# Node stage of a graph network: every second residual add on GpSimd, statistics one group later

## The diff under test

For groups of odd index GpSimd adds x to c2 instead of VectorE. GpSimd does so after it has issued the gathers of the group six later, and waits there for that c2. VectorE's step takes the statistics of group g - 3 (before, g - 2) and the normalization of g - 4 (before, g - 3); the square root and the right part of the normalization on ScalarE follow one group later as well. c2 has four buffers instead of two, y has still six. The tail has four steps without a new group instead of three. The semaphore for y is split in two, one for even and one for odd groups.

```diff
--- before.py
+++ after.py
@@ -56,6 +56,7 @@
 AHEAD = 18
 XS = 28
 RING = 6
+ADD_AFTER = 6
 LEFT = 3
 SLOPE = 0.01
 EPS = 1e-5
@@ -945,7 +946,7 @@
             x_cols = [sb(f"x_cols{n}", [D, U, P]) for n in range(AHEAD)]
             c1 = [sb(f"c1_{n}", [D + 1, U, P]) for n in range(2)]
             biased = [sb(f"biased{n}", [D, U, P]) for n in range(2)]
-            c2 = [sb(f"c2_{n}", [P, U, D]) for n in range(2)]
+            c2 = [sb(f"c2_{n}", [P, U, D]) for n in range(4)]
             y = [sb(f"y{n}", [P, U, D]) for n in range(RING)]
             result = [sb(f"result{n}", [P, U, D]) for n in range(RING)]
             stats = [sb(f"stats{n}", [P, U, 6]) for n in range(2)]
@@ -964,12 +965,26 @@
             pre1_ready, c1_ready = sem("pre1_ready"), sem("c1_ready")
             biased_ready, scaled_ready = sem("biased_ready"), sem("scaled_ready")
             pre2_ready, c2_ready = sem("pre2_ready"), sem("c2_ready")
-            y_ready, stats_ready, var_ready = sem("y_ready"), sem("stats_ready"), sem("var_ready")
+            y_ready = [sem(f"y_ready{n}") for n in range(2)]
+            stats_ready, var_ready = sem("stats_ready"), sem("var_ready")
             std_ready, rstd_ready = sem("std_ready"), sem("rstd_ready")
             shift_ready = sem("shift_ready")
             left_ready, right_ready = sem("left_ready"), sem("right_ready")
             result_stored = [sem(f"result_stored{n}") for n in range(RING)]
             block = phase.enter_context(nc.Block())
+
+            def add_x(engine, ops, g):
+
+                engine.wait_ge(c2_ready, g.index + 1)
+                if g.back(RING):
+                    engine.wait_ge(left_ready, g.index - RING + 1)
+                    engine.wait_ge(right_ready, g.index - RING + 1)
+                ops.tensor_tensor(y[g.index % RING][0:g.parts, :, :], c2[g.quad][0:g.parts, :, :],
+                                  xs[g.index % XS][0:g.parts, :, :], ALU.add).then_inc(y_ready[g.pair], 1)
+
+            def wait_for_y(engine, g):
+
+                engine.wait_ge(y_ready[g.pair], g.pair_round + 1)
 
             @block.sync
             def _(sp):
@@ -977,7 +992,7 @@
                     if g.back(SLOTS):
                         sp.wait_ge(x_loaded[g.slot], g.round * 16)
                     if g.back(XS):
-                        sp.wait_ge(y_ready, g.index - XS + 1)
+                        wait_for_y(sp, g.back(XS))
                     sp.dma_start(xs[g.index % XS][0:g.parts, :, :], group_rows(x, g)).then_inc(x_loaded[g.slot], 16)
                     if g.back(XS + 3):
                         store(g.back(XS + 3))
@@ -1009,6 +1024,8 @@
                             bass.IndirectOffsetOnAxis(ap=pair_first[0:g.parts, g.index * PAIRS + h:g.index * PAIRS + h + 1],
                                                       axis=0),
                         ).then_inc(gathered[g.slot], 16)
+                    if g.back(ADD_AFTER) and g.back(ADD_AFTER).pair == 1:
+                        add_x(pool, nc.gpsimd, g.back(ADD_AFTER))
 
                 pool.wait_ge(patch_ready, 2)
                 for n in range(4):
@@ -1021,6 +1038,9 @@
                                              patch[:, :], None).then_inc(patched, 16)
                 pool.wait_ge(patched, 32)
                 each_group(body)
+                for j in range(GROUPS - ADD_AFTER, GROUPS):
+                    if j % 2 == 1:
+                        add_x(pool, nc.gpsimd, Group(j))
 
             @block.tensor
             def _(pe):
@@ -1089,21 +1109,12 @@
                 def lower(g):
 
                     dve.wait_ge(scaled_ready, g.index + 1)
-                    v.scalar_tensor_tensor(out=c2[g.pair][0:g.parts, :, :], in0=pre2[g.index % 3][0:g.parts, :, :],
-                                           scalar=1.0, in1=c2[g.pair][0:g.parts, :, :],
+                    v.scalar_tensor_tensor(out=c2[g.quad][0:g.parts, :, :], in0=pre2[g.index % 3][0:g.parts, :, :],
+                                           scalar=1.0, in1=c2[g.quad][0:g.parts, :, :],
                                            op0=ALU.mult, op1=ALU.max).then_inc(c2_ready, 1)
 
-                def add_x(g):
-
-                    dve.wait_ge(c2_ready, g.index + 1)
-                    if g.back(RING):
-                        dve.wait_ge(left_ready, g.index - RING + 1)
-                        dve.wait_ge(right_ready, g.index - RING + 1)
-                    v.tensor_tensor(y[g.index % RING][0:g.parts, :, :], c2[g.pair][0:g.parts, :, :],
-                                    xs[g.index % XS][0:g.parts, :, :], ALU.add).then_inc(y_ready, 1)
-
                 def take_stats(g):
-                    dve.wait_ge(y_ready, g.index + 1)
+                    wait_for_y(dve, g)
                     for u in range(U):
                         last = v.bn_stats(stats[g.pair][0:g.parts, u, :], y[g.index % RING][0:g.parts, u, :])
                     last.then_inc(stats_ready, 1)
@@ -1141,34 +1152,33 @@
                                                rstd[g.index % RING][0:g.parts, u:u + 1], ALU.subtract, ALU.mult)
                     last.then_inc(left_ready, 1)
 
-                def step(new, middle, old):
-
-                    if middle:
-                        lower(middle)
-                        add_x(middle)
-                    if old:
-                        invert(old)
-                    if middle:
-                        take_stats(middle)
-                    if old:
-                        shift_means(old)
-                        normalize_left(old)
+                def step(new, third, fourth, fifth):
+
+                    if third:
+                        lower(third)
+                        if third.pair == 0:
+                            add_x(dve, v, third)
+                    if fifth:
+                        invert(fifth)
+                    if fourth:
+                        take_stats(fourth)
+                    if fifth:
+                        shift_means(fifth)
+                        normalize_left(fifth)
                     if new:
                         leak1(new)
-                    if middle:
-                        moments(middle)
+                    if fourth:
+                        moments(fourth)
 
                 def body(g):
-                    step(g, g.back(2), g.back(3))
+                    step(g, g.back(2), g.back(3), g.back(4))
 
                 v.memset(eps[:, :], EPS).then_inc(const_ready, 1)
                 for n in range(2):
                     v.memset(c1[n][D:D + 1, :, :], 1.0).then_inc(const_ready, 1)
                 each_group(body)
-                before_last, last = Group(GROUPS - 2), Group(GROUPS - 1)
-                step(None, before_last, Group(GROUPS - 3))
-                step(None, last, before_last)
-                step(None, None, last)
+                for j in range(GROUPS, GROUPS + 4):
+                    step(None, *(Group(j - n) if j - n < GROUPS else None for n in (2, 3, 4)))
 
             @block.scalar
             def _(act):
@@ -1198,9 +1208,9 @@
 
                 def scale(g):
                     act.wait_ge(pre2_ready, g.index + 1)
-                    if g.back(2):
-                        act.wait_ge(y_ready, g.index - 1)
-                    s.activation(c2[g.pair][0:g.parts, :, :], pre2[g.index % 3][0:g.parts, :, :], ACT.Copy,
+                    if g.back(4):
+                        wait_for_y(act, g.back(4))
+                    s.activation(c2[g.quad][0:g.parts, :, :], pre2[g.index % 3][0:g.parts, :, :], ACT.Copy,
                                  scale=SLOPE).then_inc(scaled_ready, 1)
 
                 def root(g):
@@ -1225,13 +1235,13 @@
                 def body(g):
                     if g.back(2):
                         scale(g.back(2))
-                    if g.back(3):
-                        root(g.back(3))
+                    if g.back(4):
+                        root(g.back(4))
                     if g.on(2):
                         clear_empty(g.on(2))
                     bias(g)
-                    if g.back(4):
-                        normalize_right(g.back(4))
+                    if g.back(5):
+                        normalize_right(g.back(5))
                     if g.on(AHEAD):
                         x_copy(g.on(AHEAD))
 
@@ -1242,13 +1252,12 @@
                 clear_empty(Group(1))
                 each_group(body)
                 scale(Group(GROUPS - 2))
-                root(Group(GROUPS - 3))
-                normalize_right(Group(GROUPS - 4))
+                root(Group(GROUPS - 4))
+                normalize_right(Group(GROUPS - 5))
                 scale(Group(GROUPS - 1))
-                root(Group(GROUPS - 2))
-                normalize_right(Group(GROUPS - 3))
-                root(Group(GROUPS - 1))
-                normalize_right(Group(GROUPS - 2))
+                for j in range(GROUPS - 3, GROUPS):
+                    root(Group(j))
+                    normalize_right(Group(j - 1))
```

## What the kernel has to compute

```python
def _egnn_conv(x, src, dst, edge_attr, W_msg, W_edge, W_root, b):
    msg = x[src] @ W_msg + edge_attr @ W_edge
    agg = jax.ops.segment_max(msg, dst, num_segments=x.shape[0])
    agg = jnp.where(jnp.isneginf(agg), 0.0, agg)
    return agg + x @ W_root + b

c1 = leaky_relu(_egnn_conv(x, src, dst, edge_attr, W1_msg, W1_edge, W1_root, b1))
c2 = leaky_relu(_egnn_conv(c1, src, dst, edge_attr, W2_msg, W2_edge, W2_root, b2))
y = x + c2
out = (y - mean(y)) / sqrt(var(y) + 1e-5)      # over the 96 features, all float32
```

## The kernel as it stood

| | |
|---|---|
| median of three runs | 1418.21 us (1416.85 to 1418.58) |
| the profiled execution, its own time | 1418.56 us |
| its span in the profile | 1416.4 us |
| node stage: first gather, first leaky ReLU of VectorE | 1045.8 us, 1057.3 us |
| VectorE busy, whole span | 1164.3 us (82%) |
| ScalarE busy, whole span | 744.4 us (53%) |
| TensorE busy, whole span | 1115.0 us (79%) |
| GpSimd busy, whole span | 947.0 us (67%) |

### One profiled run, no edit

How to read it: one execution, slowest core, us unless ns; L and a number is a source line. 1 busy time by engine, 2 the same in 40 slices (tenths; PEclk the granted TensorE clock), 3 DMA queues, 4 the chain that set the end, 5 groups by cost and what they waited for, 6 DMA issues and landing times.

```text
span 1416.4 us, 22538 instructions
## 1 busy us (share of the span) xinstructions
PE 1115.0 (79%) x6096; PEld 714.9 (50%) x6096; DVE 1164.3 (82%) x3369; ACT 744.4 (53%) x1669; POOL 947.0 (67%) x999
## 2 busy tenths in 40 slices
PE   3777777775877748788778778887669999999986
PEld 1444444443665535455445445554346666666653
DVE  4699899997986847877777878887509999999999
ACT  1222222222655524444444434443259999999986
POOL 7777777777777757777777777777447555555540
PEclk9799999998999979999999989999779999999998
DMA  7556566564776657777787778777568877777541
GB/s 160 160 152 166 154 160 163 163 175 109 231 212 188 184 143 206 237 223 236 219 237 232 224 203 245 227 231 215 165 199 234 241 221 220 220 218 217 178 146 65
DMA packets 228096, 275.49 MB, mean 194 GB/s; under 512 B 95551, under 2 KB 168519, under 8 KB 227972
## 3 DMA queue, kind: packets, MB, share of 16 engines
q1 hardware_dynamic: 146602, 113.44, 27.2%
q0 software_dynamic: 38176, 77.02, 24.8%
q10 hardware_dynamic: 43194, 83.59, 15.8%
HBM read 171.09 MB, written 102.82 MB: 193 GB/s over the span
## 4 chain that ended last, share of the span: by engine, by line
DVE 24%; POOL 13%; DMA 9%; issue 8%; PE 7%; ACT 1%; ACTq 0%; SPq 0%; POOLq 0%; DVEq 0%
POOL item_b L765 13%; DMA item_b<-near,index_b 6%; DVE c L1085 5%; DVE result L1138 4%; DVE stats L1108 4%; DVE y L1102 4%; DVE c L1092 3%; PE messages_b L792 2%; DVE mean_var L1116 2%; PE picked L207 2%; PE pre_b L782 2%; PE pre_b L778 1%; PE rows_tb L800 1%; DMA patch<-both,patch_from 1%; DMA feat_b<-src_side 1%
## 5 line engine op out<-in xcount | busy, mean ns | idle before, releaser
L398 POOL DMA_INDIRECT item<-in_x,src_all x392 | 382.1, 975 | 121.8 <-issue 118.5
L765 POOL DMA_INDIRECT item_b<-near,index_b x392 | 370.6, 945 | 131.1 <-issue 108.5
L1006 POOL DMA_INDIRECT item_n<-both,pair_first x196 | 186.8, 953 | 148.3 <-ACT item_n L1180 101.3
L226 DVE TENSOR_TENSOR_SCAN messages_b<-bars,messages_b 96x512 f32<-96x512 bf16 x98 | 125.8, 1284 | 97.6 <-PE messages_b L792 96.2
L226 DVE TENSOR_TENSOR_SCAN messages<-bars,messages 96x512 f32<-96x512 bf16 x98 | 125.9, 1285 | 72.9 <-issue 47.4
L207 PE MATMUL picked<-high,src_hot 128*128 128x196 bf16 x784 | 165.7, 262 | 12.8 <-DVE unused L215 12.7
L207 PE MATMUL picked<-low,src_hot 128*128 128x196 bf16 x784 | 164.2, 261 | 0.0
L913 ACT ACTIVATE lower_b<-pre_b,bias_low 96x512 f32<-96x512 f32 x98 | 66.9, 682 | 179.2 <-PE pre_b L782 177.7
L455 PE MATMUL hist<-cols_hot,rows_hot 125*128 125x392 bf16 x400 | 106.7, 396 | 58.3 <-DVE cols_hot L545 58.3
L1180 ACT ACTIVATE item_n<-item_n,filled 128x192 f32<-128x192 f32 x392 | 144.7, 440 | 10.7 <-DMA item_n<-both,pair_first 10.7
L215 DVE SCALAR_TENSOR_TENSOR unused<-iota,src_col,picked 128x196 bf16<-128x196 int16 x392 | 143.4, 401 | 0.0
(11 more groups left out here) (141 smaller groups left out, 2229.5 us busy)
## 6 DMA issues: line engine op xcount, KB each, us to landing
both<-rows_both ACTq DMA_DIRECT2D x97, 384.0 KB
src_side<-feat ACTq DMA_DIRECT2D x97, 256.0 KB, 2.6
feat_b<-src_side SPq DMA_DIRECT2D x97, 256.0 KB, 4.5
near<-rows_both ACTq DMA_DIRECT2D x97, 192.0 KB
rows_both<-near SPq DMA_DIRECT2D x97, 192.0 KB, 3.7
xs<-in_x SPq DMA_DIRECT2D x97, 192.0 KB, 3.6
out<-result SPq DMA_DIRECT2D x97, 192.0 KB, 3.4
src_row<-src_rows SPq DMA_DIRECT2D x98, 128.0 KB
```

Of the source, the lines that this page charges most:

```text
L226: return nc.vector.tensor_tensor_scan(found, bars[:, bass.ds(g.start, g.width)], found, first, ALU.add, ALU.max)
L398: p.indirect_dma_start(item[g.slot][0:g.parts, u, 0:D], None, x[:, :], bass.IndirectOffsetOnAxis(ap=src_all[0:g.parts, g.index * U + u:g.i ...
L765: nc.gpsimd.indirect_dma_start(item[g.slot][0:g.parts, u, :], None, near[:, :], bass.IndirectOffsetOnAxis(ap=index[g.slot][0:g.parts, u:u ...
L1006: nc.gpsimd.indirect_dma_start(item[g.index % ITEMS][0:g.parts, 2 * h:2 * h + 2, :].rearrange("p u d -> p (u d)"), None, both[:, :], bass. ...
```

## Forecast, written ahead of the run

The prediction took VectorE to set the pace, busy 39.60 of 40 us. Shorter steps were to save 8 to 10 us and the tail to cost 1 to 2, about 7 us less in sum: 1411 us, range 1402 to 1425.

## On the chip

The kernel needs nearly the same time, 0.39% less.

| | before | after |
|---|---|---|
| median of eight runs | 1417.62 us (1415.15 to 1419.09) | 1411.17 us (1409.52 to 1414.93) |
| ratio, with its 95% interval | | 0.9961 (0.9949 to 0.9973) |
| span of the profiled execution | 1416.4 us | 1409.1 us |
| first gather of the node stage | 1045.8 us | 1042.9 us |
| from there to the end of the span | 370.6 us | 366.3 us |

A forecast was written before the change was run, and what follows sets the result against it.

The forecast's parts named there:

- the term that left the steps with the add as long as they were: Steps where VectorE still adds x: predicted unchanged in length, 0 us gained or lost, as no slack is carried across a step.
- tie to ScalarE's bias: ScalarE's bias ends 0.33 us before VectorE takes it up: a step without the add shortens by 0.33 us at most.
- the running part: 48 steps without the add, each 0.16 to 0.2 us shorter: 8 to 10 us less.
- the longer tail: End of the node stage: one step more, estimated to cost 1 to 2 us.
- The way to the slower side: GpSimd's add takes 2 us or more or holds up VectorE's accesses: about 1432 us; chance of slower 0.25.

## Looking back

### Why the time was right and the reason was not

The forecast was 1411 us, the kernel took 1411.17 us. Range and direction held, but the forecast put the gain down to the add that VectorE no longer does, and for most groups that was wrong. That the two times meet so closely is luck: the node stage has its whole gain of 4.3 us without GpSimd's adds, from the statistics taken a group later and the four buffers of c2.

**What bounds the stage.** The forecast took VectorE for the engine that sets the pace, as it was busy 39.60 of 40 us. The main cause of the measured time is another: in both kernels the pace of most groups is set by a loop over two steps, and the add was taken out of a step that is not in it. In the kernel before, ScalarE's step from the square root to the scaled copy of the second layer (3.50 us) is followed by VectorE's step from the maximum to the moments (3.74 us), 7.24 us for two groups; after the change it is 7.12 us, and the step of VectorE in it is the one that still has the add. Moving ScalarE's copy of the columns out of that stretch of its order, with no work removed, brought the kernel before from 3.618 to 3.530 us a group and to a ratio of 0.9954 (0.9936 to 0.9971), as much as the whole change. About two thirds of those 0.09 us a group is the wait for the scaled copy; the rest is a normalization that, with the move, no longer took 0.07 us longer in nearly every second step. VectorE's busy time was 39.62 of 40 us with the move too: without it, a wait of 0.08 us in every second step hid under the overlapping ends of its instructions. VectorE's own time for a group is that 3.530 us, as it also is without the move in the last groups (3.527 us), for which ScalarE copies no columns.

**Where the gain was to come from.** The forecast had the steps without the add 0.16 to 0.2 us shorter and the others unchanged, as no slack is carried across a step. Measured for groups 11 to 71 were 3.35 us without and 3.77 us with the add, from 3.62 on average: minus 0.27 and plus 0.15 us. So what failed in the forecast is the term that left the steps with the add as long as they were, and with it the add as the source of the gain. The slack is not carried, but the loss is: a step that ends early meets the scaled copy of ScalarE, which comes no earlier, and the step behind it waits. With VectorE doing all adds again, and the rest of the change kept, the pace stayed at 3.559 to 3.562 us, the same as with GpSimd's adds, and the node stage was 366.4 to 366.9 us long, against 366.3 us for the change and 370.6 us before (one trace of each kernel, two of the change). The adds on GpSimd are worth 0.06 us a group in the last groups, which copy no columns and where the loop does not bind (3.412 against 3.469 us). There the forecast's tie to ScalarE's bias holds: the step without the add is 3.35 us long, as its leaky ReLU waits for the bias, and the step with it stays at 3.47 us, so an add taken away saves 0.12 us, somewhat less than the 0.16 to 0.2 us forecast. Most of that goes back into the tail, which was 0.4 to 0.8 us longer with GpSimd's adds than with all adds on VectorE.

**What paid instead.** The loop became 0.12 us shorter, of 7.24, in the step that keeps the add. About half is the statistics taken a group later: they start 0.03 us sooner after the reciprocal, and the normalization starts 0.02 to 0.03 us sooner after them; the kernel with that part of the change alone, and two buffers of c2 as before, took 3.587 us a group instead of 3.618, and 368.7 us in the node stage. The other half is a normalization that took 0.07 us longer in nearly every second step before, in steps where a gather started 0.61 to 0.64 us after the start of the normalization, and no longer does in the step with the add, where the gather starts 0.43 to 0.45 us after it. That the place of the gather is the cause was seen in the coincidence only.

**The sum.** 8 to 10 us were forecast for the running part and 7.2 us were measured from the first to the last leaky ReLU (348.8 to 341.6 us), 1.3 us of it in the first eleven groups, where the stage fills; 1 to 2 us were estimated for the longer tail and 2.9 us were measured, 1.9 us of it in one more round of root and normalization and 1.1 us behind the last normalization, in the last store. So the node stage gained 4.3 us where 7 us were expected, in both profiles of the change. The ratio of the runs says 3.8 to 7.2 us; the first profile of the change was another 3.0 us shorter ahead of the node stage, where nothing was changed. The forecast met the median through a mechanism that does not hold for most groups, with a gain that was sized too large and a tail that was sized too small.

**GpSimd.** The add was estimated at 0.9 to 1.2 us and takes 1.00 us. GpSimd had room for it, as forecast: it waits 42.0 us for c2 before 37 adds. The gathers stayed far enough ahead, too: between 1140 and 1417 us ScalarE's 284 clearing instructions have 0.0 us of idle time before them. The way to the slower side, that the add holds up VectorE, exists but lies where nothing is lost: VectorE's shift of the means took 0.46 us instead of 0.14 under it, in the step without the add, whose leaky ReLU waits for ScalarE's bias anyway. The Trainium skill, Perfetto Trace Analysis, section Optimizing Scalar/DVE Operations, says that moving operations between VectorE and GpSimd might not help, since the two share a read port. In groups 11 to 71 it did not help here either, but because of the loop; the 0.3 us at the shift lay in the wait for the bias.

**With the loop out of the way the add counts.** With the columns copied earlier on ScalarE as well, the change took 1403.53 us (ratio 0.9885, 0.9867 to 0.9903) and 3.416 us a group. Against the 3.530 us of the kernel before with the same move, about 0.06 us come from the later statistics and about 0.06 us from the adds on GpSimd (3.469 us is the pace with all adds on VectorE where no columns are copied).

### What to carry to other kernels

An engine that the profile shows busy 39.60 of 40 us can still be waiting, under the overlapping ends of its instructions; follow the starts of one instruction from step to step, and where steps of two lengths alternate, look for a loop over two steps through another engine's order. Work taken from every second step buys nothing while the loop turns through the other one. Before work is moved to another engine, try to move what lies between the two ends of such a loop to another place in its engine's order: it removes no work, and here moving one copy on ScalarE was worth as much as the whole change.

### What the runs showed of the hardware

VectorE's shift, one element for each partition with two inputs from SBUF, took 0.46 us instead of 0.14 when GpSimd's add was running, and ended within 0.03 us of the end of that add (for one, 1261.96 + 0.46 against 1261.40 + 1.00); the statistics beside it (1261.34), with one input, kept their 0.71 us. That agrees with the Trainium skill, SBUF — State Buffer, section Who interferes with whom: a VectorE instruction with two SBUF inputs contends with a GpSimd instruction that reads SBUF.

The other way round, a gather's issue on GpSimd took 1.30 us on average instead of 0.95 when it started 0.04 to 0.3 us after the start of VectorE's add (38 gathers of the change, 1.10 to 1.33 us, shorter the later they started); gathers of the change that did not start within an add took 0.94 to 0.98 us. Only a start after that of the add shows this: in the kernel before with the columns copied earlier, 74 gathers started up to 0.3 us ahead of an add and took 0.94 to 0.96 us.
